# Moving two half products of a projection stream ahead of a Gram product in a one-core recurrence kernel

## The chip, the cores and the metric

The kernel runs on one core of a Trainium2 chip. The metric is the device time of one launch in microseconds (us). The kernel before takes 705.05 us, the median of 3 runs (704.95 to 706.53).

## What is computed

The reference is one post-norm decoder layer on `x` of shape 4 x 1024 x 256: a gated recurrence with a residual and a layer norm, then an alignment of a context (4 x 154 x 256) to the result by dynamic time warping, then a Fourier-domain linear layer. The change touches the recurrence alone:

```python
xz = einsum('btd,ed->bte', x, Win); xi, z = split(xz, 2)
lam = exp(-8 * softplus(omega) * sigmoid(xi @ Wl.T + bl))
v = xi @ Wv.T + bv
# h0 = xi[:, 0]; then for every token t:
Qh = h - 2 * v_t * (sum(v_t * h) / sum(v_t * v_t))
h = lam_t * Qh + (1 - lam_t) * xi_t
...
out = einsum('bti,di->btd', silu(z) * h, Wout)
```

## The kernel before, in words

`recurrence_block` works on the 1024 tokens in 8 **groups** of 128 tokens (all 4 batches at once), and each group in 4 **chunks** of 32 tokens. Within a chunk the recurrence is solved as a triangular system; between chunks only the state h is handed on. TensorE's program for one group is `body(g, par, chain, do_vx, do_zl)`. It is run for g = -1 (no chain yet), then by a loop for g = 0 to 5, then for g = 6 and g = 7. In this text they are called body -1 to body 7. A body overlaps three groups:

- the **chain** of group g: for each chunk n a product with the state (`chain_q`, L240), a scalar step on VectorE (`qs`, L649), a product that spreads it (`chain_p`, L248), and on VectorE three steps, of which the last is the scan `H` (L664);
- the **Gram product** of group g + 1 (`gram`, L208), which needs all of `KB` from VectorE (L571, L590), and behind it the triangular inverse of that group: `t_start` on VectorE (L600 to L623, first instruction the masking L600, last the transpose `St` L623), then four **levels**. A level is: a small product y on TensorE (`level_y`, L223), a copy `Ym` on ScalarE (L396), a small product t (`level_t`, L232), and on VectorE the mask L630, the sum L632 and the transpose L635 (after level 3: L640). L214 is a tiny bf16 product that carries a wait;
- the **stream** of projections (L182): 16 products, each in two halves (k = 0, 1) of 128x128 by 128x512. In order: v3 and x0 to x3 of group g + 1, then l0 to l3, z0 to z3 and v0 to v2 of group g + 2. Halves are numbered 0 to 31, so v3 is 0 and 1, x3 is 8 and 9, l0 to l3 are 10 to 17, z0 is 18 and 19, z1 is 20 and 21. A half shows in the trace as two matmul records. `project` waits, before the first half of a product, for ScalarE to have emptied the same of four banks: z of a column c waits for `ev["l"]`, the sigmoid of l of that column.

In a body the order on TensorE is written out by hand. The numbers at the head of the file say up to which half the stream has gone at each station: `P0_AT` before the first chunk's rest, `Q_AT` at `chain_q` of chunks 1 to 3, `GRAM_AT` at the Gram product, `LEVEL_AT` at the first level. `stream(a, b)` issues the halves a to b - 1. Between `chain_q` and `chain_p` of a chunk stands one half; between y and t of a level stands one, and between t and the next y one.

ScalarE empties l0 to l2 in two parts (L384): the chunks 0 to 2 first, and chunk 3 only once VectorE has finished the scan `H` of the chain's chunk 3 (the buffer is `lam[par]`, which that scan reads). l3 is emptied whole after them (L378), then the table is switched and z is emptied (L373).

VectorE's program has one fixed order too. After the last chain scan come L585 (`make_b`), L590 (`make_kb`, the last input of the Gram product), L576 (`make_a`), then `t_start`, then for each level: one prefix scan (L550), one `gate` product (L674), and then that level's L630, L632, L635. Level 3 has the first steps of the next chain (L647, L649) in the place of a gate. Body -1 has no gates.

Of the kernel before, what the change touches and what calls it, by code (L numbers as in the profile page):

```python
# [15 lines left out]
KD = D // P  # L16
CT = DI // P
# [8 lines left out]
LEVELS = (2, 4, 8, 16)  # L26
# [6 lines left out]
NI = T // P  # L33
NT = B * NI
EARLY_TILES = 10
P0_AT, Q_AT, GRAM_AT, LEVEL_AT = 0, (4, 8, 13), 20, 23


def token_tile(t, i):
# [9 lines left out]
def recurrence_block(nc, dram, HG, X1, ahead, cst):  # L49
# [8 lines left out]
    with ExitStack() as ctx:  # L58
# [112 lines left out]
        def _(te):  # L171
# [12 lines left out]
            def project(kind, G, par, c, k0=0, k1=KD):  # L184
                if k0 == 0:
                    start = isinstance(G, int) and G == 0
                    before = {"l": ("x", 1), "z": ("l", 0), "v": ("z", 0), "x": ("v", 0)}
                    if start:
                        before.update(l=("z", 0), v=("l", 0))
                    if not (start and kind == "z"):  # L190
                        te.wait_ge(ev[before[kind][0]], CT * (G - before[kind][1]) + c + 1)
                    if not isinstance(par, int) and (kind, c) in (("v", CT - 1), ("l", 0)):
                        carry()
                    if kind == ("z" if start else "l") and c == 0:
                        te.wait_ge(ld["x"], (G + 1) * (16 * KD))
                for k in range(k0, k1):
                    last = multiply(kind, par, c, k)
                if k1 == KD:
                    last.then_inc(pe[kind], 1)

            def gram(G, par):
                te.wait_ge(s_kb, (NCH + 1) * (G + 1))
                te.wait_ge(s_u, NCH * (G + 1))
                for n in range(NCH):
                    for c in range(CT):
                        for b in range(B):
                            s = (n * CT + c) * B + b
                            last = te.matmul(GR[L * b:L * b + L, 2 * L * n:2 * L * (n + 1)], U[:, s, :],  # L208
                                             KB[:, s, :, :], start=(c == 0), stop=(c == CT - 1))
                last.then_inc(pe_gram, 1)  # L210
# [5 lines left out]
            def level_y(G, lv):  # L216

                te.wait_ge(s_t, TOPS * G + TSTART + 3 * lv)
                carry()
                for n in range(NCH):  # L220
                    for b in range(B):
                        q = slice(L * b, L * b + L)
                        last = te.matmul(TI[q, L * n:L * n + L], N[q, n, :], St[q, n, :], start=True, stop=True)  # L223
                last.then_inc(pe_y, 1)

            def level_t(G, lv):
                te.wait_ge(act_y, len(LEVELS) * G + lv + 1)
                carry()
                for n in range(NCH):
                    for b in range(B):  # L230
                        q = slice(L * b, L * b + L)
                        last = te.matmul(TI[q, P + L * n:P + L * n + L], Ym[q, n, :], Tm[q, n, :], start=True, stop=True)  # L232
                last.then_inc(pe_t, 1)

            def chain_q(g, par, n):
                te.wait_ge(s_h, NCH * g + n + 1)
                h0 = H[n - 1]
                for c in range(CT):
                    for b in range(B):
                        last = te.matmul(CQ[L * b:L * b + L, 0:1], U[:, (n * CT + c) * B + b, :],  # L240
                                         h0[:, c * B + b, L:L1], start=(c == 0), stop=(c == CT - 1))
                last.then_inc(pe_q, 1)

            def chain_p(g, par, n):
                if n == 0:
                    te.wait_ge(s_t, TOPS * (g + 1))
                te.wait_ge(s_qs, NCH * g + n + 1)
                te.matmul(CP[:, 0:P], qs[:, 0:1].broadcast_to([P, P]), Sd[:, n, :, :],  # L248
                          start=True, stop=True).then_inc(pe_p, 1)
# [19 lines left out]
            def early_run(a, b):  # L269
                for m in range(a, b):  # L270
                    early(m // 2, m % 2)
# [19 lines left out]
            def body(g, par, chain, do_vx, do_zl):  # L291
                nxt = 1 - par
                before_last = do_vx and not do_zl

                def stream(a, b):


                    for i in range(a // KD, (b + KD - 1) // KD):
                        k0, k1 = max(a - KD * i, 0), min(b - KD * i, KD)
                        if i < 1 + CT:  # L300
                            if do_vx:
                                kind, c = ("v", CT - 1) if i == 0 else ("x", i - 1)
                                project(kind, g + 1, nxt, c, k0, k1)
                        elif do_zl:
                            n = i - 1 - CT
                            project("lzv"[n // CT], g + 2, par, n % CT, k0, k1)

                stream(0, P0_AT)
                if chain:
                    chain_p(g, par, 0)  # L310
                if not do_vx:
                    early_run(13, 16)
                stream(P0_AT, Q_AT[0])
                for n in range(1, NCH):
                    if n == NCH - 1 and before_last:
                        early_run(0, 1)
                    if chain:
                        chain_q(g, par, n)
                    stream(Q_AT[n - 1], Q_AT[n - 1] + 1)
                    if chain:  # L320
                        chain_p(g, par, n)
                    if n < NCH - 1:
                        if not do_vx:
                            early_run(14 + 2 * n, 16 + 2 * n)
                        stream(Q_AT[n - 1] + 1, Q_AT[n])
                if before_last:
                    early_run(1, 5)
                stream(Q_AT[NCH - 2] + 1, GRAM_AT)
                if do_vx:
                    gram(g + 1, nxt)  # L330
                    chain_q(g + 1, nxt, 0)
                if before_last:
                    early_run(5, 7)
                stream(GRAM_AT, LEVEL_AT)

                for lv in range(len(LEVELS)):
                    at = LEVEL_AT + 2 * lv
                    if do_vx:
                        level_y(g + 1, lv)
                    stream(at, at + 1)  # L340
                    if do_vx:
                        level_t(g + 1, lv)
                    stream(at + 1, at + 2)
                    if before_last:
                        early_run(*((7, 8), (8, 9), (9, 10), (10, 13))[lv])
                stream(LEVEL_AT + 2 * len(LEVELS), 4 * KD * CT)

            def count_outside():

                te.wait_ge(s_flag, 2)  # L350
                te.matmul(GR[0:1, 0:1], rng[:, 1:2], keep[:, 0, 1:2], start=True, stop=True).then_inc(s_flag, 1)

            body(-1, 1, False, True, True)
            with te.Fori(0, NG // 2 - 1) as pair:
                with te.Fori(0, 2) as par:
                    body(pair * 2 + par, par, True, True, True)
            body(NG - 2, 0, True, True, False)
            count_outside()
            body(NG - 1, 1, True, False, False)
# [1674 lines left out]
```

## Time and profile before

| | |
|---|---|
| median of 3 runs | 705.05 us (704.95 to 706.53) |
| profiled execution, time | 704.56 us |
| profiled execution, span | 702.8 us |
| mean granted TensorE clock | 0.892 |
| TensorE matmul busy | 585.9 us (83%) |
| VectorE busy | 570.9 us (81%) |
| ScalarE busy | 347.7 us (49%) |
| bodies -1 to 7 | about 44 us to 394 us of the span |

Times in the profile are microseconds from the start of the span. A timeline row gives start, duration, engine, line and operation, output and inputs, and how many instructions are merged into it; in brackets stands how long the engine was idle before it and whose work ended that. On VectorE a row that follows another without a wait starts a little under 0.1 us before the end that the row ahead of it shows.

### The profile page before, as it was taken

The page shows a single profiled execution, that of the slowest core. Times are in us where ns is not written, and L with a number is a line of the kernel's source. Part 1 is how long each engine was busy: PE and PEld are TensorE (multiplying, and loading weights), DVE is VectorE, ACT ScalarE, POOL GpSimd, SP SyncE. Part 2 cuts the span into 40 slices and gives each one's busy share as a digit, 9 for nine tenths or more (in the row PEclk, how much of TensorE's full clock was granted, in tenths as well). Part 3 has the DMA queues.
Part 4 walks back from the last instruction along what each step waited for, and adds up shares of the span by engine and source line. Part 5 has one row for each costly group of instructions (what it writes and reads, how often), then busy time and mean ns, then how long its engine had stood idle before and what let it go on. Part 6 is the DMA issues. An engine that isn't in the chain of part 4 may idle for free. (4 is left out here: it accounts for less than half of the span.)

```text
span 702.8 us, 24055 instructions
## 1 busy us (share of the span) xinstructions
PE 585.9 (83%) x10055; PEld 358.8 (51%) x10060; DVE 570.9 (81%) x1828; ACT 347.7 (49%) x786; POOL 13.8 (2%) x26
## 2 busy tenths in 40 slices
PE   5899998999999999999898489897777544757996
PEld 2344444444444444435376377776665332545884
DVE  4037798898989989898988779877889988886995
ACT  1376563746546464664611154554123241756897
POOL 0000000000000000000000230000001000000000
PEclk9999999999999999999989799999558555556999
DMA  9001010010101002000100250002000000000113
GB/s 305 5 1 31 2 31 3 1 30 0 30 0 30 0 0 66 0 30 0 61 3 1 78 125 2 3 2 74 9 6 1 1 3 3 3 4 2 61 61 121
DMA packets 22455, 20.91 MB, mean 30 GB/s; under 512 B 1066, under 2 KB 20837, under 8 KB 22373
## 3 DMA queue, kind: packets, MB, share of 16 engines
q1 hardware_dynamic: 22373, 19.77, 9.2%
q8 instruction: 57, 0.93, 0.5%
q14 instruction: 25, 0.20, 0.1%
HBM read 15.58 MB, written 4.19 MB: 28 GB/s over the span
## 5 line engine op out<-in xcount | busy, mean ns | idle before, releaser
L182 PE MATMUL bank<-x_all 128*128 (+1 forms) x512 | 253.0, 617 | 13.3 <-DMA x_all<-in_x_t 7.9
L182 PEld LDWEIGHTS bank<-x_all 128*128 128x128 f32 x512 | 87.7, 191 | 86.9 <-issue 73.9
L1171 PE MATMUL b_bank<-wout,HG 128*128 128x256 f32 x176 | 45.6, 404 | 8.9 <-PEq L789 8.4
L550 DVE TENSOR_TENSOR_SCAN S<-keep,lam 128x528 f32<-128x528 f32 x32 | 39.9, 1255 | 2.0 <-DVE St L623 1.2
L664 DVE TENSOR_TENSOR_SCAN H<-lam,E 128x528 f32<-128x528 f32 x32 | 40.2, 1257 | 1.1
L1171 PEld LDWEIGHTS b_bank<-wout,HG 128*128 128x128 f32 x176 | 33.1, 198 | 15.1 <-issue 8.5
L1545 PE MATMUL c_bank<-unit,Zd 32*32 32x32 bf16 x616 | 20.8, 193 | 23.3 <-DVE Zd L1776 20.8
L1498 PE MATMUL c_bank<-tri,Zd 32*32 32x32 f32 x1472 | 29.5, 250 | 10.7 <-issue 9.0
L373 ACT ACTIVATE HG<-bank 128x512 f32 (+1 forms) x32 | 18.7, 594 | 38.7 <-PE bank L182 38.7
L1736 DVE TENSOR_TENSOR_SCAN HG<-HG 128x65 f32<-128x65 f32 x92 | 32.6, 354 | 4.5 <-ACT HG L1652 1.1
L1776 DVE TENSOR_TENSOR_SCAN Zd<-F,Zd 128x65 bf16<-128x65 bf16 x93 | 32.8, 353 | 4.1 <-ACT F L1641 0.8
L214 PEld LDWEIGHTS bank<-idle 128*32 128x32 bf16 x76 | 7.0, 92 | 54.8 <-ACT Ym L396 23.3
L1498 PEld LDWEIGHTS c_bank<-tri,Zd 32*32 32x32 f32 x1472 | 28.1, 175 | 12.9 <-issue 12.9
L1855 PE MATMUL d_bank<-Mf,x2T 128*128 128x256 f32 x128 | 32.8, 378 | 0.0
L391 ACT ACTIVATE V<-bank,bias 128x512 f32<-128x512 f32 x32 | 20.8, 677 | 17.3 <-PE bank L182 17.3
L1545 PEld LDWEIGHTS c_bank<-unit,Zd 32*32 32x32 bf16 x616 | 13.4, 98 | 31.3 <-DVE Zd L1776 24.0
L1204 PE MATMUL b_bank<-ctxT,x1T 128*32 128x77 f32 x1024 | 23.1, 232 | 6.8 <-DVE Zd L1342 6.8
L410 ACT ACT_TABLE_LOAD x22 | 28.2, 1283 | 0.4
L1240 ACT ACTIVATE sd<-mv,eps 128x1 f32<-128x1 f32 x22 | 6.5, 294 | 43.2 <-DVE mv L1311 43.2
L384 ACT ACTIVATE lam<-bank,bias 128x384 f32<-128x384 f32 (+1 forms) x36 | 15.9, 477 | 22.8 <-PE bank L182 15.4
L396 ACT ACTIVATE Ym<-bank 128x128 f32<-128x128 f32 x32 | 8.9, 278 | 36.7 <-PE bank L223 36.5
L240 PEld LDWEIGHTS bank<-H,x_all 128*32 128x32 f32 x1024 | 11.8, 111 | 26.3 <-DVE H L664 23.7
(248 smaller groups left out, 1266.6 us busy)
## 6 DMA issues: line engine op xcount, KB each, us to landing
x_all<-in_x_t SPq DMA_DIRECT2D x16, 256.0 KB, 3.1
x_all<-in_x_tok SPq DMA_DIRECT2D x8, 512.0 KB, 4.8
out_y<-x_all SPq DMA_DIRECT2D x8, 512.0 KB, 2.9
HG<-in_wlv_t SPq DMA_DIRECT2D x1, 2048.0 KB, 11.3
x_all<-in_win_t SPq DMA_DIRECT2D x1, 1024.0 KB, 5.2
ctxT<-in_ctx_t SPq DMA_DIRECT2D x1, 616.0 KB, 5.5
HG<-in_win SPq DMA_DIRECT2D x1, 512.0 KB, 6.6
wout<-in_wout_t SPq DMA_DIRECT2D x1, 512.0 KB, 7.3
```

Of the source, the lines that this page charges most:

```text
L182: return te.matmul(PJ[c][:, :], lhs, xT[:, at(par), k].rearrange("p o b t -> p (o b) t"), start=(k == 0), stop=(k == KD - 1))
L391: act.activation(seg(V[par], c), bank_view(c), ACT.Identity, bias=bias[:, 1, c:c + 1]).then_inc(ev["v"], 1)
L410: act.activation(tab[:, i:i + 1], cst["eps"][:, 0:1], function)
L550: dve.tensor_tensor_scan(flat(S, n), keep[:, :, :].rearrange("p s l -> p (s l)"), flat(lam[par], n), 0.0, ALU.mult, ALU.add).then_inc(s_sc ...
L664: dve.tensor_tensor_scan(h1[:, :, :].rearrange("p s l -> p (s l)"), flat(lam[par], n), E[:, :, :].rearrange("p s l -> p (s l)"), 0.0, ALU. ...
L1171: last = te.matmul(PO[n % 2][:, 0:D], token_tile(HG[:, c], i), wout[:, c, :], start=(c == 0), stop=(c == CT - 1))
L1204: last = te.matmul(PD[jb % 2][L * b:L * b + L, HR * h:HR * h + HR], own, half_rows(ctxT[:, k, b, :], h), start=(k == 0), stop=(k == KD - 1))
L1498: last = te.matmul(turned[i % 2][q, at:at + CW], src, cst["tri"][q, 0, :], start=True, stop=True)
L1545: te.matmul(out, E[q, k, m], plus, start=True, stop=False)
L1736: dve.tensor_tensor_scan(R[:, k + 1, 1:RW], M[:, k % RING, :], Dk[:, k, :], R[:, k + 1, 0:1], ALU.min, ALU.add).then_inc(s_row, 1)
L1776: dve.tensor_tensor_scan(S[:, k, 1:TW], F[:, k, 0:LC + 1], E[:, k, 0:LC + 1], S[:, k, 0:1], ALU.add, ALU.mult).then_inc(s_path, 1)
L1855: last = te.matmul(PF[j % 4][:, 0:D], x2T[:, j % 4, k, :], Mf[:, k, :], start=False, stop=(k == KD - 1))
```

## The change

The table of stations is altered, and the levels get a table of their own. `LEVEL_AT[lv]` is now the position at level lv's y; the last half of each level's share goes behind t and the others between y and t.

```diff
-P0_AT, Q_AT, GRAM_AT, LEVEL_AT = 0, (4, 8, 13), 20, 23
+P0_AT, Q_AT, GRAM_AT, LEVEL_AT = 0, (4, 9, 14), 22, (25, 26, 28, 29, 31)
...
-                stream(GRAM_AT, LEVEL_AT)
+                stream(GRAM_AT, LEVEL_AT[0])

                 for lv in range(len(LEVELS)):
-                    at = LEVEL_AT + 2 * lv
+                    at, end = LEVEL_AT[lv:lv + 2]
                     if do_vx:
                         level_y(g + 1, lv)
-                    stream(at, at + 1)
+                    stream(at, end - 1)
                     if do_vx:
                         level_t(g + 1, lv)
-                    stream(at + 1, at + 2)
+                    stream(end - 1, end)
...
-                stream(LEVEL_AT + 2 * len(LEVELS), 4 * KD * CT)
+                stream(LEVEL_AT[-1], 4 * KD * CT)
```

Halves at each place of a body, before and after:

| place | before | after |
|---|---|---|
| ahead of q1 | 0 to 3 | 0 to 3 |
| q1 - p1 | 4 | 4 |
| p1 - q2 | 5 to 7 | 5 to 8 |
| q2 - p2 | 8 | 9 |
| p2 - q3 | 9 to 12 | 10 to 13 |
| q3 - p3 | 13 | 14 |
| p3 - Gram | 14 to 19 | 15 to 21 |
| Gram - y of level 0 | 20 to 22 | 22 to 24 |
| level 0, y - t / behind t | 23 / 24 | none / 25 |
| level 1 | 25 / 26 | 26 / 27 |
| level 2 | 27 / 28 | none / 28 |
| level 3 | 29 / 30 | 29 / 30 |
| end of the body | 31 | 31 |

TensorE in the loop's body, from `chain_p` of chunk 3 (L248) to the first instruction of the Gram product (L208); L182 is a half of the stream, `ev_x` and `ev_l` are ScalarE's emptying of x and l. Before:

```order
L248 MATMUL bank<-Sd,qs 128x128 [waits s_qs]
L182 MATMUL bank<-x_all 128x512 [waits ev_x]
L182 MATMUL bank<-x_all 128x512
L182 MATMUL bank<-x_all 128x512 [waits ev_x]
L182 MATMUL bank<-x_all 128x512
L191 ISA
L182 MATMUL bank<-x_all 128x512 [waits ev_l]
L182 MATMUL bank<-x_all 128x512
L202 REGISTER_ALU
L208 MATMUL bank<-KB,x_all 32x64 [waits s_u,s_kb]
```

The same place in the changed kernel:

```order
L248 MATMUL bank<-Sd,qs 128x128 [waits s_qs]
L182 MATMUL bank<-x_all 128x512
L182 MATMUL bank<-x_all 128x512 [waits ev_x]
L182 MATMUL bank<-x_all 128x512
L191 ISA
L182 MATMUL bank<-x_all 128x512 [waits ev_l]
L182 MATMUL bank<-x_all 128x512
L191 REGISTER_ALU
L182 MATMUL bank<-x_all 128x512 [waits ev_l]
L182 MATMUL bank<-x_all 128x512
L202 REGISTER_ALU
L208 MATMUL bank<-KB,x_all 32x64 [waits s_u,s_kb]
```

Between p3 and the Gram product stood four halves of l and two of z0; now stand three of l and four of z0 and z1.

TensorE in the loop's body, levels 0 and 1 (`s_t` is VectorE's transpose, `act_y` ScalarE's copy `Ym`), as a difference:

```order
 L223 MATMUL bank<-St,N 32x32 x16
-L182 MATMUL bank<-x_all 128x512
 L214 MATMUL bank<-idle 32x1 [waits act_y]
 L232 MATMUL bank<-Tm,Ym 32x32 x16
-L191 REGISTER_ALU
-L182 MATMUL bank<-x_all 128x512 [waits ev_l]
+L182 MATMUL bank<-x_all 128x512
 L218 REGISTER_ALU
 L214 MATMUL bank<-idle 32x1 [waits s_t]
 L223 MATMUL bank<-St,N 32x32 x16
```

The half between y and t of level 0 is gone (as is the one of level 2); the one behind t stays.

## Rows read from the trace of the kernel before

**Rows 1.** Windows: one steady body; columns: stretch, length, busy us of each engine, granted clock

```profile
191.48:232.95 41.47, 39.68 (x594) 18.67 (x595) 37.68 (x68) 23.25 (x43) 0.00 (x0) 1.00 0.04 13
```

**Rows 2.** Timeline of TensorE, body 2, from p1 to the Gram product

```profile
174.53 2.74 PE L182 MATMUL bank<-x_all 128*128 x6
178.03 0.43 PE L240 MATMUL bank<-H,x_all 128*32 128x1 f32 x32 [0.76 <-DVE H L664]
...
179.48 0.49 PE L248 MATMUL bank<-Sd,qs 128*128 128x128 f32 x2
...
185.19 3.60 PE L182 MATMUL bank<-x_all 128*128 x8
188.97 1.98 PE L182 MATMUL bank<-x_all 128*128 x4 [0.18 <-ACT lam L384]
191.48 1.99 PE L208 MATMUL bank<-KB,x_all 128*32 128x64 f32 x128 [0.53 <-DVE KB L590]
```

**Rows 3.** Timeline of VectorE, body 2, from the last KB to level 0

```profile
187.26 1.26 DVE L664 TENSOR_TENSOR_SCAN H<-lam,E 128x528 f32<-128x528 f32 x1
...
191.34 2.28 DVE L576 TENSOR_TENSOR V<-V,lam 128x2048 f32<-128x2048 f32 x1
193.54 0.42 DVE L600 TENSOR_TENSOR gm<-bank,tri 128x256 f32<-128x256 f32 x1
...
196.11 0.31 DVE L623 STREAM_TRANSPOSE St<-Tm 128x128 f32<-128x128 f32 x1
196.62 1.26 DVE L550 TENSOR_TENSOR_SCAN S<-keep,lam 128x528 f32<-128x528 f32 x1 [0.20 <-DVE St L623]
197.79 0.67 DVE L674 TENSOR_TENSOR HG<-HG,H 128x512 f32 x1
198.66 0.29 DVE L630 TENSOR_TENSOR gm<-bank,tri 128x128 f32<-128x128 f32 x1 [0.20 <-PE bank L232]
```

**Rows 4.** Timeline of ScalarE, body 2, the second parts of l

```profile
188.55 0.89 ACT L384 ACTIVATE lam<-bank,bias 128x128 f32<-128x128 f32 x3 [0.86 <-DVE H L664]
```

**Rows 5.** Timeline of VectorE, body 1: level 2's gate and mask

```profile
162.47 0.67 DVE L674 TENSOR_TENSOR HG<-HG,H 128x512 f32 x1
163.50 0.29 DVE L630 TENSOR_TENSOR gm<-bank,tri 128x128 f32<-128x128 f32 x1 [0.36 <-PE bank L232]
```

**Rows 6.** Timeline of TensorE, body 2, level 0, a half between y and t

```profile
196.58 0.45 PE L223 MATMUL bank<-St,N 32*32 32x32 f32 x32
...
198.13 0.45 PE L232 MATMUL bank<-Tm,Ym 32*32 32x32 f32 x32
```

**Rows 7.** Timeline of TensorE, body 6, level 0, nothing between y and t

```profile
363.12 0.45 PE L223 MATMUL bank<-St,N 32*32 32x32 f32 x32
363.98 0.18 PE L214 MATMUL bank<-idle 128*32 128x1 bf16 x1 [0.41 <-ACT Ym L396]
364.08 0.45 PE L232 MATMUL bank<-Tm,Ym 32*32 32x32 f32 x32
```

**Rows 8.** Timeline of all engines, body -1: Gram product, L600, first level's mask

```profile
55.95 8.85 PE L182 MATMUL bank<-x_all 128*128 128x512 f32 x20 [1.22 <-ACT X L450]
...
66.79 0.42 DVE L600 TENSOR_TENSOR gm<-bank,tri 128x256 f32<-128x256 f32 x1 [1.57 <-PE bank L208]
...
72.36 0.29 DVE L630 TENSOR_TENSOR gm<-bank,tri 128x128 f32<-128x128 f32 x1 [0.95 <-PE bank L232]
```

**Rows 9.** Timeline of TensorE, body 0, behind the Gram product

```profile
110.23 0.35 PE L240 MATMUL bank<-H,x_all 128*32 128x1 f32 x19 [1.41 <-issue]
...
113.40 0.45 PE L223 MATMUL bank<-St,N 32*32 32x32 f32 x32
```

**Rows 10.** Timeline of VectorE, body 0: level 0's mask

```profile
115.47 0.29 DVE L630 TENSOR_TENSOR gm<-bank,tri 128x128 f32<-128x128 f32 x1 [1.74 <-PE bank L232]
```

**Rows 11.** Timeline of TensorE, body 6: q3 and the Gram product

```profile
348.89 0.43 PE L240 MATMUL bank<-H,x_all 128*32 128x1 f32 x32 [1.60 <-DVE H L664]
...
358.01 1.99 PE L208 MATMUL bank<-KB,x_all 128*32 128x64 f32 x128
```

**Rows 12.** Windows in body 6, columns as in the first group; the clock is third from last

```profile
346.00:350.30 4.30, 1.72 (x37) 0.94 (x36) 4.23 (x9) 1.88 (x2) 0.00 (x0) 0.91 0.00 0
350.00:354.00 4.00, 3.65 (x10) 3.02 (x11) 3.93 (x8) 0.00 (x0) 0.00 (x0) 0.50 0.00 0
354.00:360.00 6.00, 6.00 (x165) 5.07 (x165) 5.97 (x8) 0.00 (x0) 0.00 (x0) 0.81 0.01 3
363.00:366.00 3.00, 2.58 (x73) 1.97 (x73) 2.21 (x7) 1.19 (x3) 0.00 (x0) 1.00 0.02 5
```

## The prediction

> **What bounds the kernel now.** I read the busy time by stretch first, then the timelines of TensorE and VectorE over one body, then the same timelines in the bodies that differ. In a steady body of 41.47 us TensorE shows 39.68 us busy and VectorE 37.68 [rows 1]. Both look full, so the shares don't say which one sets the pace; the idle entries do. TensorE waits for VectorE ahead of q2 (0.76 us, for the scan H) and ahead of the Gram product (0.53 us, for KB), and for the emptied l0 ahead of z0 (0.18 us) [rows 2]. That l0 is emptied when the chain's last scan H is done: the scan starts at 187.26 and shows 1.26 us [rows 3], ScalarE starts at 188.55 [rows 4], z0 at 188.97. VectorE waits for TensorE ahead of the masks of the levels: 0.20 us at level 0 [rows 3], 0.36 at level 2 [rows 5]. So the body is one loop on VectorE with short waits, and what counts is how late TensorE delivers two things: the Gram product, and the product t of each level.
>
> **What the change gains: the levels.** No instruction is added or removed; on no engine but TensorE does the order change, and no DMA or queue is touched.
>
> A half costs 0.86 us in a row of halves: eight records take 3.60 us and six take 2.74 [rows 2]. With a half between y and t, t starts 1.55 us after y (198.13 - 196.58) [rows 6]. The last body has levels without a half there, and t starts 0.96 us after y (364.08 - 363.12), held by the copy Ym [rows 7]. So t comes 0.59 us sooner at levels 0 and 2. VectorE can't use all of it, because the prefix scan and the gate stand ahead of the mask in its queue. The gate starts at 197.79 and shows 0.67 us; a row without a wait starts about 0.07 us before that end, so the mask could start at 198.39 and starts at 198.66 [rows 3]: gain 0.27 at level 0. At level 2 the same sum is 162.47 + 0.60 = 163.07 against 163.50 [rows 5]: gain 0.43. Together 0.70 us a body, at least 0.56 if only the idle time shown comes back. The half behind t stays and is over before the next transpose, so levels 1 and 3 keep their waits. ScalarE empties z2 and z3 between the copies as before, and z3 is now ready earlier, so its table switch moves away from Ym of level 2.
>
> **What it costs: the Gram product.** The half moved to the gap between p1 and q2 fills idle time: TensorE would be done at 174.53 + 2.74 + 0.86 = 178.13, where q2 starts at 178.03 [rows 2]. The delay of 0.1 us is taken up before p2, which starts only at 179.48 because VectorE is still busy ahead of qs. But this half buys nothing later. Everything up to l3 is now over one half sooner, at 185.19 + 2.74 = 187.93, and there TensorE stops, because z0 needs the emptied l0, which hangs on the chain's last scan. z0 stays at 188.97, and the wait before it grows from 0.18 to 1.04 us. Behind it stand four halves where two stood: 1.98 + 2 x 0.86 = 3.70 us, less the 0.04 to 0.07 by which the next instruction starts before a shown end, so the Gram product starts at about 192.63 and not at 191.48 [rows 2], where it waits for KB now. The idle 0.53 us is used up, and **the Gram product is 1.15 us late**.
>
> Is there slack behind it? In body -1 VectorE waits for it 1.57 us, at 66.79, which gives the delay from the Gram product's start at 64.73 (55.95 + 8.85 - 0.07) to L600 as 2.06 us [rows 8]. In body 2 that gives 191.48 + 2.06 = 193.54, and L600 starts at 193.54 [rows 2, 3]; the multiply before it, 191.34 + 2.28, leaves VectorE free at the same moment. So there is no slack on either side, and the 1.15 us go on to VectorE whole. Behind L600 on VectorE stand t_start, the prefix scans, the gates and the next chain, none of which can pass it.
>
> **The sum.**
> - Bodies 1 to 5: + 1.15 - 0.70 = + 0.45 us each, 2.25 together.
> - Body -1: no l waits for a chain there, so both halves of z1 lie ahead of the Gram product, which VectorE already waits for: + 1.72. It has no gates, and VectorE waits 0.95 us at the mask [rows 8], so each of levels 0 and 2 gives the whole 0.59: - 1.18. Net + 0.54.
> - Body 0: TensorE stops for 1.41 us in the middle of the product behind the Gram product, with "issue" as the reason, and VectorE waits 1.74 us for level 0 [rows 9, 10]. If that stop moves along with the Gram product, level 0 gives 0.59 and level 2 0.43: + 1.15 - 1.02 = + 0.13. If it ends at the same moment whatever stands before it, y of level 0 stays at 113.40, t comes 0.59 sooner and the body gains 1.02. I take + 0.13, since body 0 is the loop's first pass and the stop stands at one place of the program; the other end is kept for the range.
> - Bodies 6 and 7: body 6 has levels without halves in both kernels, and moving x3 ahead of p2 leaves its Gram product behind seven pieces of other work. 0.
>
> Together 0.54 + 0.13 + 2.25 = + 2.9 us on the profiled execution of 704.56 us. That execution lies 0.5 us under the median of 705.05, and the same + 2.9 on the median gives **708.0 us** rounded, 0.4% slower. A difference of 0.3% (2.1 us, to 707.2) is about what a measurement of this kernel can tell from no change.
>
> Bounds. Below: body 0's stop stays in place, - 1.2 against the sum, so + 1.8. Above: the masks regain the shown idle time alone, 0.14 us less in six bodies, + 0.8. A further unknown is TensorE's clock in body 6. After q3's wait of 1.60 us [rows 11] the granted clock falls to 0.50, that is from 2.4 to 1.2 GHz, from about 350 us, and 0.81 over 354 to 360 says that some 2.3 us of that stretch are at 1.2 GHz too [rows 12]. TensorE is never idle between there and the Gram product at 358.01, so a longer fall delays it: the 1.7 us of work left at full clock would take 3.4, + 1.7 at most. A shorter fall gives nothing, as VectorE has no slack of its own there either.
>
> **A rule that speaks against the change.** Emptying the levels leaves TensorE idle inside levels 0 and 2, and 1.04 us ahead of z0. The nearest rows for the levels are those of body 6, where the levels have no half between y and t and only products of `wout` behind it, and the granted clock is 1.00 [rows 12]. The Trainium skill, page "TensorE: Matmul & The Clock Gate", section "HAM oscillation — how this bites in real kernels", says that idle gaps between bursts of matmuls can put the array back to the low clock again and again. By it the sum would be that of the last rival below; the trace shows such a fall once in this part of the kernel, and there with far less work around the gap.
>
> **The rivals.**
> 1. *The levels give back as much as the Gram product costs.* If VectorE's mask followed t and not the gate, levels 0 and 2 would give 0.59 each, 1.18 a body against 1.15, and the result would be + 0.54 (body -1) and - 0.03 in each of six others: 705.4 us. Something between, together with body 0's stop standing still, gives 705 to 707. For it speaks that TensorE really is 0.59 sooner; against it that the gate is there in VectorE's order, with its 0.67 us.
> 2. *The Gram product's delay costs nothing* (the other side: faster). If VectorE had 1.15 us of slack between the multiply L576 and the mask L600, only the gains would be left: six times - 0.70, + 0.54: - 3.7, 701.4 us. It decides from the point at which the multiply ends later than 2.06 us after the Gram product's new start. Against it: both meet at 193.54 now.
> 3. *The clock falls in every body.* The four halves at 1.2 GHz take 3.4 us more, the Gram product 1.8 more, some 5 us in each of six bodies: about 738 us.
>
> **How the numbers follow.** My sum 0.66, its own range 706.8 to 710.3; of that some 0.04 lies under 707.2. Rival 1 0.23, rival 2 0.07, rival 3 0.04. The range 705.3 to 710.3 takes in my sum with its bounds and nearly all of rival 1, and leaves out rivals 2 and 3 and some of each tail. Faster by over 0.3%: 0.07. Within 0.3%: 0.23 + 0.04 = 0.27. Slower by over 0.3%: 0.62 + 0.04 = 0.66.
>
> **What the changed profile would show.** Right: in a steady body z0 begins about 1.0 us idle after l3, with the second parts of l on ScalarE as releaser; the Gram product follows z1 with no idle time; L600 waits about 1.1 us for it in bodies 0 to 5 and about 3.3 in body -1; the masks of levels 0 and 2 no longer wait, those of levels 1 and 3 wait 0.36 and 0.69 as before; a steady body takes 41.9 us instead of 41.5; q2 has no idle time and p2 is on time. Wrong: z0 starts sooner after the scan, L600 doesn't wait, the masks of levels 0 and 2 still wait, or the granted clock leaves 1.00 between 60 and 340 us.

## The result and the profile after

The changed kernel took 711.43 us (median of 6 runs, 710.12 to 714.05) against 705.79 us (6 runs, 704.72 to 707.65) of the kernel before in the same job: a ratio of 1.007, 95% interval 1.0047 to 1.0092. The forecast was 708.0 with a range up to 710.3: the direction was right, the size was not. Two later jobs with 12 runs of the change each gave 709.65 and 709.71 us, ratios 1.0033 (1.0012 to 1.0054) and 1.0032 (1.0006 to 1.0057).

The profiled execution took 710.35 us, its span is 708.6 us, mean granted clock 0.891; TensorE is busy 584.7 us, VectorE 572.2. First the steady body, TensorE's timeline in body 3, the body behind the one of [rows 2]:

```profile
231.32 3.70 PE L182 MATMUL bank<-x_all 128*128 x8 [1.04 <-ACT lam L384]
234.95 1.99 PE L208 MATMUL bank<-KB,x_all 128*32 128x64 f32 x128
...
240.05 0.45 PE L223 MATMUL bank<-St,N 32*32 32x32 f32 x32
...
241.02 0.45 PE L232 MATMUL bank<-Tm,Ym 32*32 32x32 f32 x32
```

TensorE stops 1.04 us ahead of z0, released by the emptied l0. Four halves stand behind it, and the Gram product follows them with no wait, 3.63 us after z0's start where it was 2.51 in [rows 2]. Then t comes 0.97 us after y, as in [rows 7]. The same body on VectorE (answers to [rows 3, 5]):

```profile
237.01 0.42 DVE L600 TENSOR_TENSOR gm<-bank,tri 128x256 f32<-128x256 f32 x1 [1.04 <-PE bank L208]
...
241.26 0.67 DVE L674 TENSOR_TENSOR HG<-HG,H 128x512 f32 x1
241.85 0.28 DVE L630 TENSOR_TENSOR gm<-bank,tri 128x128 f32<-128x128 f32 x1
...
245.04 0.29 DVE L630 TENSOR_TENSOR gm<-bank,tri 128x128 f32<-128x128 f32 x1 [0.36 <-PE bank L232]
...
247.22 0.67 DVE L674 TENSOR_TENSOR HG<-HG,H 128x512 f32 x1
247.80 0.28 DVE L630 TENSOR_TENSOR gm<-bank,tri 128x128 f32<-128x128 f32 x1
```

L600 waits 1.04 us for the Gram product; the masks of levels 0 and 2 follow the gate's start by 0.59 and 0.58 us and no longer wait; level 1 waits 0.36 as before. The window of one body, with the columns of [rows 1], gives 41.95 us:

```profile
234.95:276.90 41.95, 39.29 (x595) 19.00 (x594) 37.48 (x68) 22.80 (x41) 0.00 (x0) 1.00 0.09 28
```

The starts of L600 in bodies -1 to 6 are the ruler for all that follows; the last column is the span.

| kernel, profile | -1 | 0 | 1 | 2 | 3 | 4 | 5 | 6 | span |
|---|---|---|---|---|---|---|---|---|---|
| before | 66.79 | 108.81 | 151.99 | 193.54 | 235.01 | 276.58 | 318.05 | 360.08 | 702.8 |
| change | 68.51 | 110.51 | 153.20 | 195.15 | 237.01 | 278.97 | 320.82 | 362.06 | 708.6 |
| change, e1 | 68.85 | 110.83 | 152.83 | 194.77 | 236.63 | 278.56 | 320.42 | 361.67 | 704.3 |

From 1 to 5 each body is 0.38 to 0.40 us longer (forecast 0.45), and body -1 starts L600 1.72 us later (forecast 1.72). At body 6 the change is 1.98 us late. But its span is 5.8 us longer. The other 3.8 us come behind: 1.5 us in body 6's levels, about 2.1 us at the start of the next block and 0.2 us later. Body 6's levels, TensorE's timeline and a window (answers to [rows 7, 12]; the clock is third from last):

```profile
364.97 0.18 PE L214 MATMUL bank<-idle 128*32 128x1 bf16 x1 [1.24 <-DVE St L623]
...
366.50 2.08 PE L265 MATMUL bank<-wout,HG 128*128 128x256 f32 x4
...
370.89 1.13 PE L265 MATMUL bank<-wout,HG 128*128 128x256 f32 x4
```

```profile
366.00:370.00 4.00, 3.99 (x72) 2.77 (x72) 2.10 (x6) 0.79 (x2) 0.00 (x0) 0.57 0.00 0
```

The clock falls to 1.2 GHz for most of 366 to 370, and four records of L265 take 2.08 us there and 1.13 once it is back. ScalarE's last normalization of the recurrence (L433) starts 38.1 us after L600 of body 6 instead of 36.6 (400.2 - 362.06 against 396.7 - 360.08). The other piece is on VectorE: where the next block begins, the copy L1042 shows 2.89 us (1.12 before), because the engine stands still between its first few instructions and the next; the first L1307 behind it starts 11.4 us after that normalization instead of 9.3 (411.60 - 400.2 against 406.02 - 396.7). The change's VectorE timeline:

```profile
403.06 2.89 DVE L1042 COPY wave<-tri 128x32 f32<-128x32 f32 x1
```

And the same row of the kernel before:

```profile
399.60 1.12 DVE L1042 COPY wave<-tri 128x32 f32<-128x32 f32 x1
```

### The profile page after: what moved, and what is told of

Read it like the earlier page. It is cut to its first block and busy times, and to the rows that moved or that the text cites. A ratio compares the mean times of both kernels' runs of the same rounds, so it can differ in the third digit from the quotient of the medians.

```text
span 708.6 us, 24060 instructions
## 1 busy us (share of the span) xinstructions
PE 584.7 (83%) x10060; PEld 361.0 (51%) x10060; DVE 572.2 (81%) x1828; ACT 344.5 (49%) x786; POOL 13.8 (2%) x26
## 5 line engine op out<-in xcount | busy, mean ns | idle before, releaser
L182 PE MATMUL bank<-x_all 128*128 (+1 forms) x512 | 247.8, 614 | 18.7 <-DMA x_all<-in_x_t 8.2
L182 PEld LDWEIGHTS bank<-x_all 128*128 128x128 f32 x512 | 89.3, 191 | 101.6 <-issue 84.1
L658 DVE TENSOR_TENSOR E<-V,bank 128x512 f32<-128x512 f32 x32 | 21.8, 680 | 2.4 <-DVE HG L674 1.3
L214 PE MATMUL bank<-idle 128*32 128x1 bf16 x76 | 13.5, 177 | 12.2 <-ACT Ym L396 7.3
```

What stands on the lines that cost most here:

```text
L182: return te.matmul(PJ[c][:, :], lhs, xT[:, at(par), k].rearrange("p o b t -> p (o b) t"), start=(k == 0), stop=(k == KD - 1))
L658: dve.tensor_tensor(E[:, :, 1:L1].rearrange("p (c b) l -> p c b l", c=CT), V[par][:, s0:s0 + CB, :].rearrange("p (c b) l -> p c b l", c=CT ...
```

## The experiments

**What is open:** are the two late pieces part of the change or of the moment?

**e1, the change again.** No edit.

> The changed kernel once more, for its scatter. Theory A (the loss beyond the forecast comes from moments: the clock's fall in body 6's levels and the stop at the start of the block behind the recurrence are not tied to the change): another profile shows at least one of the two pieces (1.5 us and 2.1 us) smaller, and the runs spread over 2 us or more. Theory B (the change causes both): both pieces stand again at the same places with the same sizes, and the median is 5.3 to 5.8 us above the kernel before.

Measured: 709.65 us (12 runs, 706.18 to 710.73). The profile is that of the fastest run, 706.18 us, and has neither piece: 36.6 us from L600 of body 6 to the end of the recurrence, and L1042 shows 1.12 us. The span is 4.3 us less than in the first profile of the same kernel. So both pieces come and go. But nine of the twelve runs lie at 709.0 to 710.0 us (and one at 710.73), which theory A does not explain.

**e2, the chain's stations alone, and e3, the change with body 6's stations of before.**

```diff
-P0_AT, Q_AT, GRAM_AT, LEVEL_AT = 0, (4, 9, 14), 22, (25, 26, 28, 29, 31)
+P0_AT, Q_AT, GRAM_AT, LEVEL_AT = 0, (4, 9, 14), 20, (23, 25, 27, 29, 31)
```

> The chain stations of the change (4, 9, 14), but the Gram product after 20 halves and the levels as before. In the loop's bodies both theories expect the wait ahead of q2 to go from 0.76 us to 0.1 or less, the wait ahead of z0 to grow from 0.18 to 1.04 us, and the Gram products to start where they did (within 0.1 us). In body 6 the second half of x3 stands ahead of p2, as in the change. Theory B (the longer idle time ahead of q3 in body 6 is what makes the clock fall again in its levels): the time is 1 to 2 us over the kernel before. Theory A: within 0.5 us of it.

e2: 706.80 us, ratio 0.9996 (0.9978 to 1.0014). Its TensorE timeline:

```profile
233.33 1.98 PE L182 MATMUL bank<-x_all 128*128 x4 [1.05 <-ACT lam L384]
235.84 1.99 PE L208 MATMUL bank<-KB,x_all 128*32 128x64 f32 x128 [0.52 <-DVE KB L590]
```

The half put into the gap ahead of q2 costs nothing and gives nothing: the idle time only moves to z0. From L600 of body -1 to that of body 6 it takes 293.6 us, the kernel before 293.3.

```diff
+                q_at = (4, 8, 13) if before_last else Q_AT
...
-                    stream(Q_AT[n - 1], Q_AT[n - 1] + 1)
+                    stream(q_at[n - 1], q_at[n - 1] + 1)
```

> The change, but body 6 keeps the chain stations before (4, 8, 13), so x3's second half stays behind p2 there. Theory B (idle time ahead of q3 in body 6 makes the clock fall in its levels): 1.5 us less than the changed kernel, about 709 us, and the granted clock is 1.00 in body 6's levels. Theory A: the same as the changed kernel within its scatter.

e3: 709.65 us, nine of twelve runs at 709 or more, as the change; its profile is of the execution of 705.98 us and has no second fall of the clock. So the moved half of x3 in body 6 is not what makes the change's typical run slow; theory B falls in both runs.

**e4, one half moved.** `Q_AT, GRAM_AT, LEVEL_AT = (4, 8, 13), 21, (24, 26, 28, 29, 31)`.

> Only one half is moved: the Gram product stands after 21 halves instead of 20, level 2 has no half between y and t, level 0 keeps its half, and the chain stations are those before. By the forecast's sum the Gram product starts at 188.97 + 2.80 = 191.77 in body 2's terms, 0.29 us late, and level 2 gives back 0.43: - 0.14 us in each steady body, + 0.86 - 0.59 = + 0.27 in body -1, together about - 0.5 us. If what lies behind the recurrence goes by the moment at which it starts, the time is that of the kernel before within 1 us; if the loss of 3.6 us comes from any change of the levels, it is 708 us or more.

706.24 us, ratio 0.9987 (0.9962 to 1.0013). L600 waits 0.18 us, level 2's mask does not wait, level 0's waits 0.20:

```profile
235.18 0.42 DVE L600 TENSOR_TENSOR gm<-bank,tri 128x256 f32<-128x256 f32 x1 [0.18 <-PE bank L208]
240.30 0.29 DVE L630 TENSOR_TENSOR gm<-bank,tri 128x128 f32<-128x128 f32 x1 [0.20 <-PE bank L232]
...
246.26 0.28 DVE L630 TENSOR_TENSOR gm<-bank,tri 128x128 f32<-128x128 f32 x1
```

Its steady bodies take 0.17 to 0.19 us less than before (forecast 0.14). From L600 of body -1 to that of body 6 its profile takes 291.2 us, 2.1 less than the kernel before; but the clock falls a second time in body 6's levels here too, and the way from there to the last normalization takes 39.0 us instead of 36.6. In this profile the one loss is as large as the gain.

**e5, the levels alone, and e6, the Gram product alone.** e5 has the stations `(4, 8, 13), 20, (24, 26, 28, 29, 31)` and leaves out the first halves of z2 and z3; e6 is the kernel before with extra passes.

```diff
+                    if kind == "z" and c == 0 and k == 0 and not (isinstance(G, int) and G == 0):
+                        for _ in range(2):
+                            te.matmul(PJ[c][:, :], win_t[:, k, DI:DI + P], xT[:, at(par), k].rearrange("p o b t -> p (o b) t"), start=True, stop=True)
```

> The gain of the levels alone. The first halves of z2 and z3 are left out of groups 1 to 7 (their columns of the gate are computed from the second half alone), so that levels 0 and 2 have nothing between y and t while the Gram product keeps its 20 halves and three halves stand behind it. The forecast's terms: - 0.70 us in each steady body, - 1.18 in body -1, - 0.4 to - 1.0 in body 0, together - 5.1 to - 5.7 us up to the Gram product of body 6. If the gate did not bind VectorE, - 1.18 a body and - 8 us.

> The delay of the Gram product alone. The kernel before, with two extra passes of z0's first half ahead of z0 in bodies -1 to 5 (they are overwritten, the result is the same), so the Gram product stands behind four halves after the emptied l0, as in the change, and the levels are untouched. The forecast's terms: + 1.15 us in each steady body, + 1.72 in body -1, + 0.5 to + 1.15 in body 0: + 8.0 to + 8.6 us. If VectorE had slack behind the Gram product, + 2 us or less.

| us, less the kernel before | body -1 to 0 | 0 to 1 | 1 to 5, each | 5 to 6 | sum |
|---|---|---|---|---|---|
| e5, levels alone | - 1.06 | - 1.19 | - 0.73 | - 0.79 | - 5.97 |
| e6, Gram product alone | + 1.13 | - 0.45 | + 1.13 | - 0.04 | + 5.16 |
| change | - 0.02 | - 0.49 | + 0.39 | - 0.79 | + 0.26 |

These are differences of the L600 starts; e6 and the change have 1.72 more ahead of the first L600. The two halves of the sum stand alone as they were forecast: 0.73 for 0.70, 1.13 for 1.15. In e6 L600 waits 1.03 us and the levels are as before. The expected sums were missed in both, mostly because body 0 (the column 0 to 1) took less than reckoned: e5 gives - 5.97 for - 5.1 to - 5.7, e6 + 6.9 with its 1.72 for + 8.0 to + 8.6. In e6 TensorE's stop of [rows 9] is gone. The whole kernels took 703.58 us (ratio 0.9929, 0.9896 to 0.9961) and 714.66 us (1.0093, 1.0059 to 1.0127). e5 as a whole gains less than its row; in its profile the clock is low for some 10 us in body 6's levels, and L433 starts 40.5 us after L600 instead of 36.6.

**e7 and e8, a shift.** The same extra passes, two and four, in body -1 only.

> The kernel before with the same two extra passes, in body -1 only: the whole rest of the program starts 1.72 us later and is otherwise the same. If all that follows keeps its lengths, + 1.7 us. If the clock's falls and the stop at the start of the next block go by the moment at which they are met, the difference is off 1.7 by 1 to 3 us, and the profile shows where.

> As the run before, with four extra passes: + 3.4 us if all that follows keeps its lengths; off by 1 to 3 us, and by another amount than with two passes, if it goes by the moment. At 3.4 us the start of the block behind the recurrence falls at the same moment as in the changed kernel (403.0 us of the span).

e7: 709.96 us (+ 2.5 on the median of the job's kernel before), e8: 709.16 (+ 1.7). Double the shift, and no more time. Their first L600 are late as reckoned, 68.67 and 70.32. From body 0's L600 to body 1's e7 takes 44.94 us and e8 41.62, against 43.18 before. In e8 TensorE's stop in body 0 [rows 9] is gone. In e7 it is there, 1.65 us, and right behind it the clock falls, inside the loop: six records that take 2.84 us before take 4.22 (TensorE's timeline and a window):

```profile
112.62 4.22 PE L182 MATMUL bank<-x_all 128*128 x6
114.00:117.40 3.40, 3.40 (x37) 1.29 (x35) 1.61 (x2) 0.60 (x1) 0.00 (x0) 0.51 0.00 0
```

In body 6 e8 has the second fall of the clock, e7 has no fall at all. So the varying pieces don't keep their sizes when all of it is shifted; with one profile of each, and with e10 and e1 as far apart without a shift, it is not shown that the shift is what changes them.

**e9 to e12, equal kernels.**

> The kernel before against itself, for what a comparison of equal kernels shows. If the timing is fair, the ratio is 1.000 within 0.2%. Its profile shows again the four pieces that vary: the start up to the first mask L600 (66.8 to 69.4 us so far), TensorE's stop in body 0 (0 to 1.65 us), the clock in body 6's levels (0 to 3.9 us) and VectorE's stop at the start of the next block (0 to 1.8 us).

> The changed kernel a third time. If the recurrence is all that differs, its median lies 2.0 to 3.3 us above the kernel before in the same job; if the change makes the varying pieces more frequent, 4 us or more, and its profile has the fall of the clock in body 6 or the stop at the start of the next block once more.

> The changed kernel, one more look. In all profiles of it the steady bodies are 41.9 us, L600 waits 1.04 us in each and the sum of the loop's bodies is the same within 0.1 us once TensorE's stop in body 0 is taken out; what differs between profiles are the four varying pieces.

> The kernel before, one more look: steady bodies of 41.5 us, L600 without a wait, and the four varying pieces with sizes inside the spread seen so far.

e9 (the kernel before against itself): 705.78 us, 1.0003 (0.998 to 1.0026). e10: 709.71. The single runs took 713.03 (e11, change) and 707.40 (e12, before). The clock in body 6 tells their profiles apart. e11, windows in body 6's levels:

```profile
366.00:370.00 4.00, 3.61 (x79) 2.58 (x73) 2.13 (x7) 0.61 (x2) 0.00 (x0) 0.61 0.00 0
370.00:374.00 4.00, 3.60 (x71) 2.55 (x72) 2.23 (x7) 0.46 (x2) 0.00 (x0) 0.50 0.01 4
```

Of the change's four profiles three have this second fall, and their way from L600 of body 6 to the end of the recurrence is 38.1, 40.3 and 40.3 us instead of 36.6; of the three profiles of the kernel before none has it. That is 3.7 us, and the change's cluster at 709.7 us lies 3.5 us above its fastest run. The mean granted clock of each run speaks for it too: of the 31 plain runs of the change 15 have 0.885 or less, all of them at 709 us or above, and the five under 709 us have 0.888 or 0.889. But eleven more runs at 709 us or above have 0.886 to 0.891, so the clock is not shown to be all of the cluster.

**e13 to e18, TensorE kept busy in body 6.** Filler products that nobody reads, in idle time only: ahead of q3 (three, or five in the change), of p3 (two) and of level 0 (two).

```diff
+            def fill(n):
+                for _ in range(n):
+                    te.matmul(TI[:, 2 * P:4 * P], cst["eye"][:, :], ahead["wout"][:, 0, :], start=True, stop=True)
...
                         early_run(0, 1)
+                        fill(3)
                     if chain:
                         chain_q(g, par, n)
+                    if n == NCH - 1 and before_last:
+                        fill(2)
...
                     early_run(5, 7)
+                    fill(2)
```

> The kernel before with seven filler products in body 6 (128x256, nobody reads them) in TensorE's idle time: three ahead of q3, two ahead of p3, two ahead of level 0. Theory C (the change's typical run is 3.7 us slower than its fast ones because TensorE's clock falls a second time, in body 6's levels, after a fall near q3): the clock stays at 1.00 from 340 to 380 us, and the time is that of the kernel before or up to 1 us less, with fewer runs above 708.5 us. Theory D (the extra comes from somewhere else, such as the start of the next block): the runs spread as before.

> The changed kernel with nine fillers at the same places (five ahead of q3, where its idle time is longer). Theory C: the cluster of runs at 709 to 711 us goes, the median falls by 2 to 3.7 us to 706 to 707.5, and the difference to the filled kernel before is what the loop's bodies show, 1.3 to 2.9 us. Theory D: the median stays at 709.7.

> One half moved as in the fourth run, with the fillers of the filled kernel before. By the forecast's terms 0.5 us under the filled kernel before; with the stop in body 0 absorbed by the later Gram product up to 1.2 us. It is the candidate for a version that beats both.

> The filled change again, for its spread. Theory C: its runs have no cluster at 709 to 711 us that holds most of them, and the mean is 1.5 to 3 us over that of the filled kernel before. Theory D: two thirds of the runs lie at 709 us or above, as without fillers.

> The filled kernel before again: mean 705.5 to 706.5 us, clusters near 704.9 and 707.3.

> One half moved, filled, again: if its lead is real, its mean is 1.0 to 1.5 us under the filled kernel before and its clusters lie near 703.4 and 706; if it was chance, within 0.5 us of it.

| kernel | runs | median | mean | at 709 us or above | fastest |
|---|---|---|---|---|---|
| change (first job, e1, e10, e11) | 31 | 709.81 | 709.85 | 26 | 706.18 |
| change, filled (e14, e16) | 21 | 706.69 | 707.45 | 4 | 705.81 |
| before, filled (e13, e17) | 24 | 707.20 | 706.50 | 1 | 704.10 |
| one half, filled (e15, e18) | 24 | 704.49 | 704.83 | 0 | 703.04 |

The kernel before without fillers was at 709 us or above in 16 of 154 runs. In all six profiles with fillers the clock stays at 1.00 in body 6; in 12 of the 14 without it falls there. The windows of e1, without fillers, over 350 to 360 us:

```profile
350.00:355.00 5.00, 3.62 (x40) 3.09 (x41) 4.93 (x10) 0.00 (x0) 0.00 (x0) 0.53 0.00 0
355.00:360.00 5.00, 5.00 (x71) 4.01 (x74) 4.97 (x4) 0.00 (x0) 0.00 (x0) 0.79 0.00 0
```

And those of e16, with fillers, where the clock is 1.00 although TensorE waits again ahead of the Gram product:

```profile
350.00:355.00 5.00, 4.70 (x53) 3.58 (x52) 4.93 (x10) 1.00 (x1) 0.00 (x0) 1.00 0.00 0
355.00:360.00 5.00, 3.98 (x19) 3.16 (x17) 4.90 (x6) 0.00 (x0) 0.00 (x0) 1.00 0.00 0
```

So the fillers keep the clock up; this is what theory C says of the profiles. In the change they are not quite free: from L600 of body 6 to the last normalization it takes 36.9 us in e14 and 36.7 in e16, for 36.6 in e1. What it says of the times is only in part borne out. The change's median is 3.1 us lower with fillers, its runs at 709 us or above are 4 of 21 and not 26 of 31, and none of the 21 has a mean clock under 0.886. But the plain change did not run in the two jobs of the fillers, and the kernel before was faster there too: a mean of 705.6 us with 1 of 56 runs at 709 or above, against 706.9 us with 10 of 64 in the jobs of the plain change. Counted from the mean of all plain runs of the kernel before in the same job, the plain change is 2.5 (e1) and 2.1 us (e10) slower, the filled one 2.7 (e14) and 1.1 us (e16); its ratios are 1.0039 (1.0021 to 1.0056) and 1.0004 (0.9986 to 1.0021). The median of e14, 708.46 us, lies outside what theory C gave (706 to 707.5), that of e16, 706.28 us, inside. That fillers make the change faster is thus likely and not shown; both kinds in one job would settle it.

They take nothing off the kernel before: the filled one is 0.7 us (e13) and 1.1 us (e17) above the plain one of its own job in the mean, by the ratios no difference, 1.0014 (0.9999 to 1.0029) and 1.0007 (0.9987 to 1.0026). Between the two filled kernels the means differ by 2.0 us in one job and 0.1 in the other (expected there: 1.5 to 3), their fast clusters (706.2 and 704.9) by 1.3 us; the recurrence's own loss is + 1.25 us in e1. One half moved and filled leads the filled kernel before by 1.3 and 2.0 us in the mean. Against the plain kernel before it is 0.9991 (0.9976 to 1.0006) and 0.9989 (0.9969 to 1.0010): it beats the filled change in both jobs, and by its intervals its lead over the kernel before is not shown.

## Why the prediction was right or wrong

- *The bound.* Right: VectorE's order sets the pace, and the Gram product and t are what it waits for. e5 and e6 show the two terms apart.
- *Levels, 0.70 a body.* Right: 0.73 (e5). The gate and not t now releases the mask, so rival 1's 1.18 is out.
- *Gram product, + 1.15.* Right: 1.13 (e6); L600 waits 1.04 us in the change and 3.29 in body -1. The half in the gap ahead of q2 only moves idle time (e2). Rival 2 is out. Rival 3 too: in all four profiles of the change the clock is 1.00 in the loop's bodies.
- *Steady body.* 0.39 for 0.45.
- *Body 0, + 0.13.* Mis-sized: - 0.49 to - 1.18 in the change's profiles. The stop in the product behind the Gram product is 1.41 us in [rows 9], and 0.88, 0 (no entry), 0.61 and 0.15 us in the change. The end kept for the range, - 1.02, was the nearer one; letting the stop move along with the Gram product at its full size was the mistake. Why it is shorter stays open: in e6, with the late Gram product alone, it is gone, but in e8 it is gone too, where the Gram product of body 0 is not late within its body.
- *The recurrence's sum* up to L600 of body 6 is then + 1.25 (e1, with the forecast's 1.72 for body -1) to + 1.98, for + 2.9.
- *Body 6, 0.* This is the step that failed. The text counted the work there and bounded one thing, a longer first fall of the clock ahead of the Gram product. It took the granted clock of 1.00 in body 6's levels [rows 12] as safe. In three of the change's four profiles the first fall comes 1.7 to 2.8 us after q3's start and lasts 3.4 us, where it lasts 6.8 us in [rows 12]'s profile. TensorE is then done ahead of level 0 and waits 1.24 us there (0.38 before), and the clock falls again in the levels, where VectorE has no cover: 1.5 us in the first profile, 3.7 in two others. The wait alone does not do it: e12, e7 and e3 show 1.23 or 1.24 us as well and no second fall. With the fillers neither fall is there. The rule of the Trainium skill (page "TensorE: Matmul & The Clock Gate", section "HAM oscillation — how this bites in real kernels") was weighed against the loop's bodies and priced as a fall in every one of them. There the change's traces kept 1.00; in body 6 they agree with it, with 0.57 over 366 to 370 us behind the wait of 1.24.
- *The next block.* The text had no term for it. In the first profile it adds 2.1 us, and in e1 nothing; it varies in both kernels.
- *The range.* Its upper terms, 0.8 and 1.7 us over the sum, give 710.5 us and not 710.3; 711.43 lies above either. In the profiled execution the forecast was 707.5 for the measured 710.35: body 0 took 0.6 us less than its term, and the bodies behind it 0.3 less, body 6's levels put 1.5 us on top, and what follows 2.3.
- *The number of runs.* Six runs on each side put the difference at 5.6 us; with 12 of the change against 35 and 23 it is 3.2 and 2.7. The kernel has clusters some 2 us apart, and in the first job none of the kernel before's six was at 709 us or above.

Not settled: why the change meets the first fall late more often. Of the 14 profiles without fillers two (e7, e12) have no fall near q3. In the five where it came ahead of q3's start or within 0.8 us behind it there was no second fall; where it came 1.7 to 2.9 us behind it, there was one in six of seven (e3 is the exception). The kernel before has had the early kind in two profiles and no fall at all in the third. With so few profiles, that the change itself makes the late kind more frequent rests on the run times. What sets the moment was not tried. Nor is the start of the next block settled: L1042 shows 1.12, 2.03 or 2.89 us in kernels of every sort (1.12 in e1 and 2.89 in e11, the same kernel; 1.12 and 2.03 in the kernel before), so nothing ties it to the change.

## What to carry to other kernels

Work moved into idle time helps only if what follows can start sooner; here the next item hung on another engine's result, and the gap moved instead of closing. Before moving matmuls out of a stretch, look at what the granted clock does at its edges and in the bodies that leave the loop, and not in the steady body alone: this change cost 0.4 us a body where it was meant to act, and in three of four profiles there were 1.5 to 3.7 us more where it was not. And where equal runs fall into clusters 2 to 4 us apart, compare clusters and pieces of the trace, for a median of six can stand in either. Put what is compared into one job: the mean of the same kernel moved by 1.8 us between jobs.

## What the runs showed of the hardware

- Three more pieces vary between executions of one kernel, beside the clock in body 6. The first is the start-up: L600 of body -1 starts at 66.79 to 69.33 us in the kernel before. In the slowest of those profiles the granted clock is 0.51 from 33.9 to 37.4 us, and 36 records that take 15.69 us in the others take 17.25:

```profile
34.23 17.25 PE L182 MATMUL bank<-x_all 128*128 128x512 f32 x36 [2.69 <-ACT HG L373]
```

- The second is TensorE's stop with the reason "issue" in the loop's first pass, 1.28 to 1.68 us in three profiles of the kernel before and none to 0.88 us in four of the change. In e7 it was 1.65 us and the clock fell behind it. The third is VectorE's stop at the start of the next block, in three sizes.
- The clock can fall twice in one body: behind a first fall that began 1.7 to 2.9 us after q3's start there was a second one in body 6's levels in six of seven profiles, at a cost of 1.3 to 3.9 us from L600 of body 6 to the last normalization. Seven to nine products of 128x256 in gaps, which nobody reads, kept it at 1.00 there in six profiles of six.
